# Merge and finish between the two halves of the row addition, in a graph layer kernel

## The chip, the cores and the metric

The kernel runs on one core of one Trainium2 chip. The metric is the time of one execution on the device, in microseconds (us). The engines are TensorE (PE; its weight loads are listed as PEld), VectorE (DVE), ScalarE (ACT), GpSimd (POOL) and SyncE (SP); each works through its own instructions in order and meets the others at semaphores.

## The reference, cut to what matters

One layer of a graph network over N = 6250 nodes and E = 106250 edges, sorted by destination, with H = 128 features:

```python
h   = relu(layernorm(x))
hn  = relu((h - bn_mean) * rsqrt(bn_var + 1e-5) * bn_weight + bn_bias)
msg = relu(hn[src] + edge_attr) + 1e-7
ex  = exp(msg * t - segment_max(msg * t, dst)[dst])
agg = segment_sum(msg * ex / segment_sum(ex, dst)[dst], dst)
y   = (agg + hn) @ W1 + b1
y   = relu(layernorm(y) * ln_weight + ln_bias) @ W2 + b2
out = x + h + y
```

So for every edge a row `hn[src]` is fetched from DRAM and added to the edge's own row; per destination there is a maximum, a sum of exponentials and a weighted sum; and then a two-layer network works on the nodes.

## The kernel before, in words

The rows `hn` and `x + h` are made first and stored to DRAM. Then the edges are worked through in 56 chunks of 15 tiles of 128 edges (the last one has 6 tiles). A chunk's destinations lie in one window of 128 nodes, so a chunk ends in a window of results.

For chunk k the order is:

1. POOL gathers the 15 tiles of rows, one indirect DMA each (L510), into one of three row buffers; SP has loaded the edge rows (L370).
2. DVE adds both in two instructions (L819), tiles 0 to 7 and tiles 8 to 14; the two halves are `c.halves`. Each raises `s_add` by one.
3. ACT applies the relu to each half (L579) and scales it to logits (L586).
4. PE transposes the logits (L993), DVE runs a forward (L795) and a backward (L802) segmented maximum over them, and `carry_gap` (L808) compares with the last chunk.
5. PE transposes back and subtracts (L1004, L1006, `gap`, in four groups), ACT takes exponentials (L597, one per group), and DVE weights the messages in two halves (L824).
6. DVE builds the one-hot matrix (L786), and PE sums by destination with 30 matmuls (L1013, L1015).
7. ACT copies the sums into the table (L604); DVE merges the column that this chunk shares with the last one (L830, `merge`).
8. DVE divides (L841 to L847, `aggregate`) and adds `hn` (L852, `mlp_input`). PE has transposed the window of `hn` (L1023) into the PSUM tile `PM`. PE does the first layer (L1027, L1028), ACT copies it out (L611), DVE takes its moments (L856 and on), ACT normalises, PE transposes (L1032, L1033), ACT activates (L640), PE projects (L1037 to L1039).
9. DVE adds the window of `x + h` to the projection in `PM` (L878, `finish`), and SP stores it (L443).

This is a software pipeline. In one turn of the loop, DVE works at four chunks: it scans chunk c, adds the rows of n = c + 1, merges and aggregates m = c - 1, and finishes w = c - 2. The order on each engine is written out by hand in a function `turn`. DVE's is: forward scan, backward scan, carry gap, addition of n, merge of m, finish of w, aggregation of m, one-hot of n, weighting (first half), moments, weighting (second half), moments.

These places wait for what the change touches. ACT's relu of each half waits for `s_add` (L579). POOL waits for both halves of chunk k - 3 before it gathers chunk k into the same buffer (L507). The first instruction of `aggregate` waits for the merge's own semaphore `s_mrg`. PE's L1023 writes into `PM` and so waits for `s_res`, which the finish raises; on PE it stands between the second and the third group of `gap`, so groups 3 and 4, the hidden layer and the transposes of chunk n stand behind it. SP waits for `s_res` before it stores the window, and the loads of the next windows and of the next `cap` row stand behind that on SP's queue. The next sums on PE wait for `s_mrg`. The merge waits for ACT's table copy (L604) and factor (L591), the finish for the projection (L1039) and for the store of two windows before.

Of the kernel before, what the change touches and what calls it, by code (L numbers as in the profile page):

```python
# [42 lines left out]
def build(nc, x, src, dst, ea, bn_w, bn_b, bn_m, bn_v, t_in, W1, b1, ln_w, ln_b, W2, b2, out):  # L43
# [5 lines left out]
    with ctx:  # L49
# [234 lines left out]
        def wait_count(eng, s, n):  # L284

            if not isinstance(n, int) or n > 0:
                eng.wait_ge(s, n)
# [5 lines left out]
        def of(t, k):  # L293

            return t[0:1, k:k + 1] if isinstance(k, int) else t[0:1, bass.ds(k, 1)]
# [399 lines left out]
        def _(v):  # L695
# [86 lines left out]
            def onehot(c):  # L782
                wait_count(v, s_sum, c.k - 1)
                d = dl[:, c.k, :] if c.peeled else dl[:, bass.ds(c.k, 1), :].rearrange("p a j -> p (a j)")
                n = c.tiles
                v.tensor_tensor(OH[:, c.par, 0:n, :], iotaP.rearrange("p (a n) -> p a n", a=1).to_broadcast([P, n, P]),  # L786
                                d[:, 0:n].rearrange("p (j a) -> p j a", a=1).to_broadcast([P, n, P]), ALU.is_equal).then_inc(s_oh, 1)

            def forward_scan(c):
                v.wait_ge(s_capr[c.u % CAPS], 16 * c.rounds(CAPS))  # L790
                v.wait_ge(s_zT, c.k + 1)
                caps = cap[:, c.u % CAPS, :]
                before = Mb[:, 1 - c.par, CE - 1:CE]
                n = c.edges
                v.tensor_tensor_scan(zM[:, 0:n], caps[:, 0:n], zM[:, 0:n],  # L795
                                     before, ALU.min, ALU.max).then_inc(s_fwd, 1)

            def backward_scan(c):
                caps = cap[:, c.u % CAPS, :]
                v.wait_ge(s_fwd, c.k + 1)  # L800
                n = c.edges
                v.tensor_tensor_scan(Mb[:, c.par, 0:n][:, ::-1], caps[:, 1:n + 1][:, ::-1], zM[:, 0:n][:, ::-1],  # L802
                                     -BIG, ALU.min, ALU.max).then_inc(s_scan, 1)

            def carry_gap(c):
                v.wait_ge(s_scan, c.k + 1)
                before = Mb[:, 1 - c.par, CE - 1:CE]
                v.scalar_tensor_tensor(carry[:, c.slot:c.slot + 1], cap[:, c.u % CAPS, 0:1], before, Mb[:, c.par, 0:1],  # L808
                                       ALU.min, ALU.subtract).then_inc(s_gap, 1)

            def add_rows(c):
                v.wait_ge(s_g[c.slot], 16 * (T * c.rounds(SLOTS) - (T - c.tiles)))
                if c.last:
                    v.wait_ge(s_tail, 16 * 3)
                else:
                    v.wait_ge(s_ea[c.slot], 16 * c.rounds(SLOTS))
                v.sem_inc(s_turn_dve, 1)
                for a, b in c.halves:
                    v.tensor_tensor(S[:, c.msg, a:b, :], S[:, c.msg, a:b, :], S[:, c.row, a:b, :], ALU.add).then_inc(s_add, 1)  # L819

            def weight(c, n):
                for a, b in c.halves[n:n + 1]:
                    v.wait_ge(s_exp, c.k * GROUPS + -(-b // 4))
                    v.tensor_tensor(S[:, c.msg, a:b, :], S[:, c.msg, a:b, :], ex[:, c.par, a:b, :], ALU.mult).then_inc(s_p, 1)  # L824

            def merge(c, nb):
                v.wait_ge(s_mcp, c.k + 1)
                v.wait_ge(s_fac, c.k + 1)
                wait_count(v, s_mrg, c.k)
                v.scalar_tensor_tensor(tab[:, :, bass.ds(nb, 1)], tab[:, :, bass.ds(nb, 1)], fac[:, c.slot:c.slot + 1],  # L830
                                       dn[:, :, 0:1], ALU.mult, ALU.add).then_inc(s_mrg, 1)

            def wait_own(s, n):

                v.wait_ge(s, n)
                v.sem_inc(s_turn_dve, 1)

            def aggregate(w, base):

                D = tab[:, 0, bass.ds(base, P)]  # L840
                v.tensor_scalar(oT[:, 0, :], D, 1e-16, None, ALU.add).then_inc(s_den, 1)  # L841
                v.scalar_tensor_tensor(oT[:, 2, :], D, SMEPS, tab[:, 1, bass.ds(base, P)], ALU.mult, ALU.add).then_inc(s_num, 1)
                v.wait_ge(s_den, w + 1)
                v.reciprocal(oT[:, 1, :], oT[:, 0, :]).then_inc(s_rec, 1)
                v.wait_ge(s_num, w + 1)
                v.wait_ge(s_rec, w + 1)
                v.tensor_tensor(oT[:, 2, :], oT[:, 2, :], oT[:, 1, :], ALU.mult).then_inc(s_agg, 1)  # L847

            def mlp_input(w):
                v.wait_ge(s_agg, w + 1)  # L850
                v.wait_ge(s_xT, w + 1)
                v.tensor_tensor(oT[:, 3, :], oT[:, 2, :], PM[:, 0:P], ALU.add).then_inc(s_o, 1)  # L852

            def hidden_stats(w, par):
                v.wait_ge(s_ys, w + 1)
                v.bn_stats(st[:, :], ys[:, par, :]).then_inc(s_st, 1)  # L856

            def hidden_moments(w):
                wait_own(s_st, w + 1)
                wait_count(v, s_rs, w)  # L860
                v.sem_inc(s_turn_dve, 1)
                v.bn_aggr(mv[:, 0:2], st[:, :]).then_inc(s_mv, 1)

            def hidden_guess(w):

                v.wait_ge(s_mv, w + 1)
                v.tensor_scalar(mv[:, 2:3], mv[:, 1:2], LNEPS, None, ALU.add).then_inc(s_ve, 1)
                v.tensor_scalar(mv[:, 6:7], mv[:, 0:1], -1.0, None, ALU.mult)
                v.wait_ge(s_ve, w + 1)
                v.tensor_scalar(mvi[:, 0:1], mv[:, 2:3].bitcast(I32), 1, None, ALU.logical_shift_right).then_inc(s_half, 1)  # L870
                v.tensor_scalar(mv[:, 5:6], mv[:, 2:3], -0.5, None, ALU.mult)
                v.wait_ge(s_half, w + 1)
                v.tensor_scalar(mv[:, 3:4].bitcast(I32), mvi[:, 0:1], -1.0, float(0x5f3759df), ALU.mult, ALU.add).then_inc(s_var, 1)

            def finish(w, par, xb):
                v.wait_ge(s_o2, w + 1)
                wait_count(v, s_out, 16 * (w - 1))
                v.tensor_tensor(res[:, par, :], xw[:, xb, :], PM[:, 0:H], ALU.add).then_inc(s_res, 1)  # L878

            def turn(c):  # L880
                m, w, n = c.back(1), c.back(2), c.back(-1)
                if c.exists():
                    forward_scan(c)
                if m.exists():
                    nb = v.value_load(of(nbi, m.k), min_val=0, max_val=N)
                    base = v.value_load(of(nbc, m.k), min_val=0, max_val=N - P)
                if c.exists():
                    backward_scan(c)
                    carry_gap(c)
                if n.exists():  # L890
                    add_rows(n)
                if m.exists():
                    merge(m, nb)
                if w.exists():
                    finish(w.k, w.par, w.u % XW)
                if m.exists():
                    wait_own(s_mrg, m.k + 1)
                    aggregate(m.k, base)
                    mlp_input(m.k)
                if n.exists():  # L900
                    onehot(n)
                if c.exists():
                    weight(c, 0)
                if m.exists():
                    hidden_stats(m.k, m.par)
                if c.exists():
                    weight(c, 1)
                if m.exists():
                    hidden_moments(m.k)
                    hidden_guess(m.k)  # L910
            v.wait_ge(s_tab0, 1)
            add_rows(Chunk(0, 0))
            onehot(Chunk(0, 0))
            turns(v, turn)

            def general_vector():
# [178 lines left out]
```

## Time and profile before

| | us |
|---|---|
| median of 3 runs | 1213.81 |
| lowest and highest of them | 1208.16, 1215.94 |
| the profiled execution | 1216.01 |
| its span, first to last instruction | 1214.1 |
| DVE busy | 1049.1 (86%) |
| PE busy | 959.7 (79%) |
| POOL busy | 863.1 (71%) |
| ACT busy | 664.6 (55%) |
| mean granted clock of TensorE | 0.961 |

Busy time counts compute and, on POOL, the work of issuing a gather. Waits, branches and semaphore instructions are not in it, nor is the time between two instructions. An engine with a share below the highest can still be the one that never stops. The clock is given as a share of full speed; a value between 0.5 and 1 over a stretch means that TensorE ran at 1.2 GHz in a part of it and at 2.4 GHz in the rest.

### The profile page before, as it was taken

The page shows a single profiled execution, that of the slowest core. Times are in us where ns is not written, and L with a number is a line of the kernel's source. Part 1 is how long each engine was busy: PE and PEld are TensorE (multiplying, and loading weights), DVE is VectorE, ACT ScalarE, POOL GpSimd, SP SyncE. Part 2 cuts the span into 40 slices and gives each one's busy share as a digit, 9 for nine tenths or more (in the row PEclk, how much of TensorE's full clock was granted, in tenths as well). Part 3 has the DMA queues.
Part 4 walks back from the last instruction along what each step waited for, and adds up shares of the span by engine and source line. Part 5 has one row for each costly group of instructions (what it writes and reads, how often), then busy time and mean ns, then how long its engine had stood idle before and what let it go on. Part 6 is the DMA issues. An engine that isn't in the chain of part 4 may idle for free.

```text
span 1214.1 us, 20941 instructions
## 1 busy us (share of the span) xinstructions
PE 959.7 (79%) x6180; PEld 754.1 (62%) x6180; DVE 1049.1 (86%) x1388; ACT 664.6 (55%) x1472; POOL 863.1 (71%) x859
## 2 busy tenths in 40 slices
PE   0117997987888888988888888888898879888984
PEld 0015766675767666766757576666677567766772
DVE  7536998998998989989989899898999879998972
ACT  7613555555565656555555555555555555655553
POOL 3477777777777777777777777777777777777600
PEclk9999899999999999999999999999899989998996
DMA  9953354545454444545454545445454544453400
GB/s 246 303 146 104 104 145 121 145 122 146 123 160 138 127 139 127 142 124 142 126 144 123 151 118 152 137 125 139 125 139 125 143 121 137 126 158 107 123 23 7
DMA packets 175179, 162.49 MB, mean 134 GB/s; under 512 B 20007, under 2 KB 151099, under 8 KB 175147
## 3 DMA queue, kind: packets, MB, share of 16 engines
q1 hardware_dynamic: 147971, 104.40, 29.5%
q0 software_dynamic: 27168, 57.73, 18.3%
q8 instruction: 12, 0.20, 0.1%
q14 instruction: 20, 0.16, 0.0%
q10 hardware_dynamic: 8, 0.00, 0.0%
HBM read 148.55 MB, written 10.29 MB: 131 GB/s over the span
## 4 chain that ended last, share of the span: by engine, by line
PE 28%; POOL 20%; DVE 19%; issue 13%; ACT 12%; DMA 7%; ACTq 1%; DVEq 1%; POOLq 0%; SPq 0%
POOL S L510 19%; PE DN L1013 7%; PE DN L1015 7%; DMA S<-hn_rows,gidx 6%; DVE zM L795 5%; PE MT L1006 5%; DVE MM L802 5%; ACT MM L586 4%; DVE S L819 3%; PE zM L993 3%; PE MT L1004 3%; ACT S L579 3%; ACT tab L535 1%; DVE OH L786 1%; ACT ex L597 1%
## 5 line engine op out<-in xcount | busy, mean ns | idle before, releaser
L510 POOL DMA_INDIRECT S<-hn_rows,gidx x831 | 842.0, 1013 | 268.0 <-issue 248.7
L1013 PE MATMUL DN<-OH,ex 128*128 128x128 f32 x1662 | 327.9, 280 | 1.9 <-DVE S L824 1.9
L1015 PE MATMUL DN<-OH,S 128*128 128x128 f32 x1662 | 326.2, 279 | 0.0
L1013 PEld LDWEIGHTS DN<-OH,ex 128*128 128x128 f32 x1662 | 258.4, 196 | 3.7 <-DVE S L824 3.2
L1015 PEld LDWEIGHTS DN<-OH,S 128*128 128x128 f32 x1662 | 257.5, 196 | 0.0
L795 DVE TENSOR_TENSOR_SCAN zM<-cap,MM,zM 128x1920 f32<-128x1920 bf16 (+1 forms) x56 | 234.0, 4179 | 12.9 <-PE zM L993 10.4
L802 DVE TENSOR_TENSOR_SCAN MM<-cap,zM 128x1920 f32<-128x1920 bf16 (+1 forms) x56 | 230.2, 4111 | 1.9
L1006 PE MATMUL MT<-MM,negI 128*128 128x512 f32 (+1 forms) x444 | 229.4, 600 | 0.0
L597 ACT ACTIVATE ex<-MT 128x512 f32<-128x512 f32 x222 | 121.3, 567 | 159.6 <-PE MT L1006 159.6
L993 PE MATMUL zM<-ident,MM 128*128 128x128 f32 x831 | 121.5, 291 | 87.4 <-ACT MM L586 87.1
L819 DVE TENSOR_TENSOR S<-S 128x1024 f32<-128x1024 f32 (+1 forms) x112 | 123.7, 1146 | 72.8 <-DMA S<-hn_rows,gidx 49.9
L993 PEld LDWEIGHTS zM<-ident,MM 128*128 128x128 f32 x831 | 94.6, 147 | 122.2 <-ACT MM L586 61.1
L1004 PEld LDWEIGHTS MT<-ident,MM 128*128 128x128 f32 x831 | 103.5, 147 | 88.9 <-issue 62.4
L1004 PE MATMUL MT<-ident,MM 128*128 128x128 f32 x831 | 138.5, 289 | 11.7 <-DVE MM L802 11.6
L640 ACT ACTIVATE h<-PM,lncol 128x128 f32<-128x128 f32 x112 | 45.2, 453 | 170.6 <-PE PM L1033 167.7
L824 DVE TENSOR_TENSOR S<-S,ex 128x1024 f32<-128x1024 f32 (+1 forms) x112 | 127.1, 1135 | 1.2 <-ACT ex L597 1.2
L579 ACT ACTIVATE S<-S 128x1024 f32<-128x1024 f32 (+1 forms) x112 | 105.6, 988 | 35.9 <-DVE S L819 35.9
L586 ACT ACTIVATE MM<-S,tcol 128x1024 f32<-128x1024 f32 (+1 forms) x112 | 122.3, 1093 | 0.0
L786 DVE TENSOR_TENSOR OH<-zM,dstT 128x1920 f32<-128x1920 f32 (+1 forms) x56 | 119.3, 2130 | 0.0
L1006 PEld LDWEIGHTS MT<-MM,negI 128*128 128x128 f32 x444 | 71.6, 203 | 0.0
L626 ACT ACTIVATE nr<-nr,c,mv 128x1 f32<-128x1 f32 x168 | 65.0, 387 | 5.6
L1037 PE MATMUL PM<-w2s,h 128*128 128x128 f32 x112 | 27.9, 332 | 50.2 <-ACT h L640 50.2
(109 smaller groups left out, 835.7 us busy)
## 6 DMA issues: line engine op xcount, KB each, us to landing
S<-in_edge_attr SPq DMA_DIRECT2D x55, 960.0 KB
cap<-cap_row SPq DMA_DIRECT2D x56, 480.2 KB, 4.0
S<-hn_rows,gidx POOLq DMA_INDIRECT x831
xw<-xh_rows SPq DMA_DIRECT2D x56, 64.0 KB
hw<-hn_rows SPq DMA_DIRECT2D x56, 64.0 KB, 1.9
out_rows<-res SPq DMA_DIRECT2D x56, 64.0 KB
S<-in_x SPq DMA_DIRECT2D x8, 384.0 KB, 5.9
hn_rows<-MM SPq DMA_DIRECT2D x8, 384.0 KB
```

Of the source, the lines that this page charges most:

```text
L510: gp.indirect_dma_start(S[:, c.row, j, :], None, hn_dram[:, :], bass.IndirectOffsetOnAxis(ap=gidx[:, c.slot, j:j + 1], axis=0)).then_inc(s ...
L579: act.activation(S[:, c.msg, a:b, :], S[:, c.msg, a:b, :], ACT.Relu).then_inc(s_relu, 1)
L586: act.activation(Z[:, c.par, a * P:b * P], S[:, c.msg, a:b, :].rearrange(tiles_flat), ACT.Copy, scale=tcol[:, 0:1]).then_inc(s_z, 1)
L597: act.activation(ex[:, c.par, a:b, :].rearrange(tiles_flat), MT[g % 2][:, 0:(b - a) * P], ACT.Exp, scale=-1.0).then_inc(s_exp, 1)
L795: v.tensor_tensor_scan(zM[:, 0:n], caps[:, 0:n], zM[:, 0:n], before, ALU.min, ALU.max).then_inc(s_fwd, 1)
L802: v.tensor_tensor_scan(Mb[:, c.par, 0:n][:, ::-1], caps[:, 1:n + 1][:, ::-1], zM[:, 0:n][:, ::-1], -BIG, ALU.min, ALU.max).then_inc(s_scan, 1)
L819: v.tensor_tensor(S[:, c.msg, a:b, :], S[:, c.msg, a:b, :], S[:, c.row, a:b, :], ALU.add).then_inc(s_add, 1)
L993: ins = pe.transpose(zM[:, j * P:(j + 1) * P], Z[:, c.par, j * P:(j + 1) * P], ident[:, :])
L1004: pe.matmul(m[:, (j - a) * P:(j - a + 1) * P], Mb[:, c.par, j * P:(j + 1) * P], ident[:, :], is_transpose=True, start=(j == a), stop=False ...
L1006: pe.matmul(m[:, 0:(b - a) * P], negI[:, :], Z[:, c.par, a * P:b * P], start=False, stop=True, skip_group_check=True).then_inc(s_mT, 1)
L1013: pe.matmul(DN[:, 0:P], ex[:, c.par, j, :], OH[:, c.par, j, :], start=(j == 0), stop=(j == c.tiles - 1), skip_group_check=True)
L1015: ins = pe.matmul(DN[:, P:2 * P], S[:, c.msg, j, :], OH[:, c.par, j, :], start=False, stop=(j == c.tiles - 1), skip_group_check=True)
```

## The change

`add_rows` is split: the waits for the gathered rows and for the edge rows become a function `rows_landed`, and `add_rows(c, n)` adds one half. In `turn`, the merge and the finish now stand between the two halves. The first addition, ahead of the loop, keeps both halves together. Nothing else is changed on any engine.

```diff
-            def add_rows(c):
+            def rows_landed(c):
                 v.wait_ge(s_g[c.slot], 16 * (T * c.rounds(SLOTS) - (T - c.tiles)))
                 if c.last:
                     v.wait_ge(s_tail, 16 * 3)
                 else:
                     v.wait_ge(s_ea[c.slot], 16 * c.rounds(SLOTS))
                 v.sem_inc(s_turn_dve, 1)
-                for a, b in c.halves:
+
+            def add_rows(c, n):
+                for a, b in c.halves[n:n + 1]:
                     v.tensor_tensor(S[:, c.msg, a:b, :], S[:, c.msg, a:b, :], S[:, c.row, a:b, :], ALU.add).then_inc(s_add, 1)
...
                 if n.exists():
-                    add_rows(n)
+                    rows_landed(n)
+                    add_rows(n, 0)
                 if m.exists():
                     merge(m, nb)
                 if w.exists():
                     finish(w.k, w.par, w.u % XW)
+                if n.exists():
+                    add_rows(n, 1)
                 if m.exists():
                     wait_own(s_mrg, m.k + 1)
                     aggregate(m.k, base)
...
             v.wait_ge(s_tab0, 1)
-            add_rows(Chunk(0, 0))
+            rows_landed(Chunk(0, 0))
+            add_rows(Chunk(0, 0), 0)
+            add_rows(Chunk(0, 0), 1)
             onehot(Chunk(0, 0))
```

## Rows read from the trace of the kernel before

**Rows 1.** The page's costly groups, then the view of line L510 (columns named there).
```profile
L510 POOL DMA_INDIRECT S<-hn_rows,gidx x831 | 842.0, 1013 | 268.0 <-issue 248.7
...
L510 POOL DMA_INDIRECT S<-hn_rows,gidx x831: 940/944/1949, 55.0 to 1149.0; - x167
```

**Rows 2.** List of waits: engine, line, awaited, us in total, times, longest us.
```profile
POOL S L510 <- issue: 248.7, 816, 0.3
...
DVE S L819 <- DMA S<-hn_rows,gidx: 49.9, 15, 4.4
PE PM L1023 <- DVE res L878: 41.7, 13, 4.2
...
DVE st L856 <- ACT ys L611: 23.7, 21, 2.9
```

**Rows 3.** Timeline of an ordinary turn: start us, duration us, engine, line, operation.
```profile
630.35 0.48 PE L1039 MATMUL PM<-b2s,ones_row 1*128 1x128 f32 x2
...
630.61 2.23 DVE L819 TENSOR_TENSOR S<-S 128x1024 f32<-128x1024 f32 x2
...
631.20 1.45 POOL L510 DMA_INDIRECT S<-hn_rows,gidx  x1 [0.30 <-issue]
...
632.75 0.21 DVE L830 SCALAR_TENSOR_TENSOR tab<-tab,fac,DN 128x2 f32 x1
632.88 0.28 DVE L878 TENSOR_TENSOR res<-xw,PM 128x128 f32<-128x128 f32 x1
...
633.20 0.23 DVE L841 TENSOR_SCALAR oT<-tab 128x128 f32 x1
...
634.11 1.89 ACT L579 ACTIVATE S<-S 128x1024 f32<-128x1024 f32 x2
...
637.21 1.22 DVE L824 TENSOR_TENSOR S<-S,ex 128x1024 f32<-128x1024 f32 x1
...
637.95 1.28 POOL L510 DMA_INDIRECT S<-hn_rows,gidx  x1 [0.30 <-issue]
...
638.67 1.08 DVE L824 TENSOR_TENSOR S<-S,ex 128x896 f32<-128x896 f32 x1
...
639.54 1.03 POOL L510 DMA_INDIRECT S<-hn_rows,gidx  x1 [0.30 <-issue]
```

**Rows 4.** Timeline of a turn in which DVE waited for gathered rows.
```profile
605.37 0.94 POOL L510 DMA_INDIRECT S<-hn_rows,gidx  x1 [0.30 <-issue]
605.38 0.38 SPq L370 DMA_DIRECT2D S<-in_edge_attr  x1
...
611.05 2.23 DVE L819 TENSOR_TENSOR S<-S 128x1024 f32<-128x1024 f32 x2 [3.77 <-DMA S<-hn_rows,gidx]
...
613.32 0.28 DVE L878 TENSOR_TENSOR res<-xw,PM 128x128 f32<-128x128 f32 x1
...
613.75 0.30 PE L1023 MATMUL PM<-ident,hw 128*128 128x128 f32 x1 [3.64 <-DVE res L878]
...
619.89 0.43 DVE L856 BATCH_NORM_STATS2 st<-ys 128x6 f32<-128x256 f32 x1 [1.04 <-ACT ys L611]
```

**Rows 5.** Window sums of three turns: busy us by engine, PE clock, DMA share, GB/s.
```profile
598.61:622.01 23.40, 18.12 (x113) 13.91 (x112) 18.26 (x23) 11.49 (x26) 17.91 (x19) 0.93 0.43 122
382.39:404.40 22.01, 16.87 (x115) 13.07 (x113) 18.12 (x23) 11.47 (x25) 16.83 (x18) 1.00 0.46 127
640.36:658.78 18.42, 16.30 (x113) 13.01 (x112) 18.12 (x23) 11.07 (x25) 14.16 (x15) 1.00 0.51 141
```

**Rows 6.** The chain of waits at the end of an ordinary turn: start us, us, what.
```profile
657.76 0.99 PE zM L993 x7
...
658.78 4.23 DVE zM L795
```

**Rows 7.** Timeline around the last addition that waited for gathered rows.
```profile
1107.12 2.23 DVE L819 TENSOR_TENSOR S<-S 128x1024 f32<-128x1024 f32 x2 [3.84 <-DMA S<-hn_rows,gidx]
...
1114.46 1.29 POOL L510 DMA_INDIRECT S<-hn_rows,gidx  x1 [0.30 <-issue]
...
1117.30 1.69 POOL L510 DMA_INDIRECT S<-hn_rows,gidx  x1 [0.30 <-issue]
```

## The prediction

> **What bounds the kernel now.** The first view is the page's list of costly groups. Its largest busy group on POOL is the row gather of L510, 831 issues in 842.0 us, mean 1013 ns, and beside it the view of that one line gives the spread: 940 ns at least, 944 in the median, the first at 55.0 us and the last at 1149.0 [rows 1]. The list of waits is second. In it POOL's idle time before gathers is 248.7 us in 816 pieces, none over 0.3 us, so that is the spacing between two issues and no wait for anybody [rows 2]. From 55.0 us on POOL issues without a break, and 831 x (0.944 + 0.305) = 1038 us of its 1095 are fixed. The other 831 x (1013 - 944) ns = 57 us are stretched gathers. DVE, busier by share (86%), is the engine that stands still for POOL: 49.9 us in 15 waits before the addition L819 [rows 2]. So DVE runs a turn in about 18.4 us, POOL needs (1038 + 57) / 55.4 = 19.8 us for a chunk's 15 gathers, and every third or fourth turn DVE waits for rows.
>
> What stretches a gather is seen in an ordinary turn [rows 3]. The gather that starts at 631.20, inside the first half of the addition, takes 1.45 us, 0.51 more than the median, so it is let go at 631.71. The first half ends at about 631.84 (the pair ends at 632.84, the second half takes 1.0 of it). The gather of 637.95 takes 1.28 and is let go at 638.29, 0.14 us before the first weighting (637.21 + 1.22) ends; that of 639.54 takes 1.03 and is let go at 639.63, 0.12 before the second ends. I read: a gather that starts while L819 or L824 runs is held until 0.13 us before that instruction's end, once per gather. That is 0.51 + 0.34 + 0.09 = 0.94 us a turn. With it a turn holds exactly 14 gathers: 14 x 1.249 + 0.9 = 18.4. POOL is thus locked to DVE in ordinary turns and falls back by one gather in each.
>
> The third view, the window sums, shows three turns, from forward scan to forward scan [rows 5]: an ordinary one (18.42), one in which DVE waited for rows with TensorE's clock at 1.00 (22.01), and one with it at 0.93 (23.40). In the ordinary one the chain of waits goes through PE: the last transposes end at 657.76 + 0.99 = 658.75, and the scan starts at 658.78 [rows 6]. PE and ACT are about as long a loop there as DVE.
>
> **The change part by part.** It moves two DVE instructions, L830 and L878, from behind the second half of the addition to before it. None is added, and no DMA is issued by DVE. The waits for gathers and for edge rows stay ahead of the first half.
>
> (a) Are the moved ones ready? In the ordinary turn the first half ends at 631.84. The projection that the finish needs ends at 630.35 + 0.48 = 630.83 [rows 3], a margin of 1.0 us. In turns after a slow clock that margin goes, but there the scan waits for PE anyway. Cost 0, bound +0.3 us in some ten turns.
>
> (b) DVE's own turn. Merge to finish starts 0.13 us apart, with nothing to wait for; finish to the aggregate's first (L841) 0.32 apart, with the wait for the merge's own semaphore between [rows 3]. Now the second half fills that wait. I put it 0.20 behind the finish: finish 631.88, second half 632.08 to 633.16, L841 0.09 before its end at 633.07, against 633.20. That saves 0.13 us a turn; with spacings of 0.13 and 0.32 it saves 0.20 or 0.01.
>
> (c) The second half lands 0.32 us later. ACT's relus start at 634.11 [rows 3] and reach the second half about 0.95 later; covered by 1.9 us. If that cover went, ACT would start late by at most 0.3.
>
> (d) The gathers, next to the addition. The one released at 631.71 is followed at 632.96, and the second half now runs to 633.16, so it is held until 633.03: +0.07. In exchange the next holds come earlier: the gather that met the first weighting at 637.95 would come at 638.02 and be let go at 638.16 instead of 638.29. The turn's sum is 0.51 + 0.07 + 0.14 + 0.09 = 0.81: what DVE saves, POOL saves, and 14 gathers remain. Here a rule of the Trainium skill bears on the case. SBUF — State Buffer, "Who interferes with whom", says that a DVE instruction with two SBUF inputs contends with a GpSimd instruction that reads SBUF, and that the pair is locked for a whole instruction. The two halves are then two locks with a gap between, which speaks against the change; the trace agrees with a hold up to one instruction's end, not to the pair's.
>
> (e) But PE's loop takes 18.42 in an ordinary turn [rows 5, 6], and it isn't shortened. After one or two turns DVE waits for the transposes instead. Of 0.13 x 42 ordinary turns = 5.5 us I keep a third, -2 us; bounds 0 and -5.5.
>
> (f) The finish earlier. In a turn with late rows PE stands 3.64 us at L1023, which needs the finish [rows 4]; 41.7 us in 13 such turns [rows 2]. The addition starts at 611.05, the finish at 613.32; it would start at 612.3, 1.0 us earlier, and PE at 612.7. Everything behind it moves: gap groups, hidden layer, ys. DVE's wait of 1.04 us at 619.89 [rows 4] goes, and the turn gets about 1.05 us shorter. This isn't time off the end: POOL keeps its pace, and DVE meets the next late rows a turn sooner (every third instead of every fourth). What stays is a smaller stretch: the two weightings stood 2.6 us apart in these turns, so both could hold a gather fully, as at 1114.46 (1.29) and 1117.30 (1.69, or 0.75 lost) [rows 7]. Together again they cost 0.35 to 0.45. I take 0.25 us off in each of 14 turns, -3.5; bounds: none, and 0.75 in each, -10.5. The stores of the result and the window loads behind them on SP's queue go out up to 1 us earlier in these turns. The edge load (605.38) is tied to the sums and not moved; a last gather issued beside it at 605.37 landed for 611.05, 5.7 us later [rows 4].
>
> (g) The end. The last late addition starts at 1107.12 [rows 7], 107 us before the end of the span, and its turn gets 1.05 us shorter; a later late turn may take some back. -1, bounds +2 and -2.
>
> **Sum.** -2 - 3.5 - 1 = -6.5 us. The profiled execution took 1216.01 us (span 1214.1 and 1.9 around it): 1209.5. The median of the runs shown, 1213.81, is 2.2 below it: **1207.5**. This case's own range is 1203 to 1212.
>
> **Rivals.**
> *The gain counts in full.* If DVE's and PE's loop, not POOL, set the pace, 14 late turns would each give 1.05 us, and a part of them 1.4 more where TensorE's clock no longer falls (23.40 at 0.93 against 22.01 at 1.00) [rows 5]: 14.7 + 4 x 1.4 = 20, off 1213.8 is 1194; with (e)'s upper bound it is near 1190. The same side is reached by POOL's stretch falling from 57 to 42 us: 1198. For it: 41.7 us of waits at L1023. Against it: POOL has no gap at all. The Trainium skill, TensorE: Matmul & The Clock Gate, "HAM oscillation — how this bites in real kernels", holds that idle gaps of PE bring the slow clock; by that the drops, and with them their share of this rival, would become fewer. Chance 0.15, 1190 to 1202.
> *Hidden altogether.* POOL's stretch stays 57 us, the chip's scatter remains: 1213.8, 1211 to 1216. For it: POOL's unbroken row. Chance 0.22.
> *Slower: gathers are held twice at the addition.* The place is the released gather's successor, 1.249 us after the first half lets go. The second half ends 1.32 us after the first by (b), 1.44 with the wide spacing. It costs if that distance is well over 1.25 and the weightings don't give it back: 0.19 x 56 = 10.6 us, less the tail: 1213.8 + 7 = 1221, and up to 1229 if the moved instructions hold gathers too (0.13 us a turn, one spacing). For it: the two weightings stand 1.32 apart, end to end, and the second does hold again, by 0.09 [rows 3]. Against it: the lock gives back in (d). Chance 0.13.
>
> **How the numbers follow.** Forecast 0.50, in full 0.15, hidden 0.22, slower 0.13. The range 1197 to 1220 leaves out about half of the first and half of the last rival, and the far ends of the sum. About 1% (12 us) can be told from no change: faster than 1201.7 holds most of the first rival and 0.03 of the forecast, 0.16; slower than 1225.9 a third of the last and little else, 0.05; within 0.79.
>
> **What would show it.** (b): L841 follows the second half by -0.1 us and comes 0.13 sooner after the addition's start. (d): in ordinary turns four stretched gathers instead of three, the new one by under 0.1. (e): more waits of L795 on L993. (f): waits of PE at L1023 fall from 3.6 us to about 2.6 each while the count of DVE's waits on gathers rises over 15; POOL still has only its 0.3 us gaps and its mean gather falls from 1013 to about 1005 ns. If POOL shows gaps, or the mean gather moves by more than 20 ns, or DVE's waits on gathers vanish, the account of the bound is wrong.

## The result, and the profile after

The kernel after takes 1196.37 us in the median of 6 runs (1195.39 to 1198.52), the kernel before 1213.36 in 6 runs of the same series (1208.16 to 1218.89). The ratio is 0.9876, with a 95% interval of 0.9853 to 0.9899: 17 us faster. The profiled executions are 20.2 us apart (1216.01 and 1195.77). The prediction had 1207.5 and a range down to 1197, so the result lies just outside it: the way was right, and the size was taken for 6 us where it was 17. Among the kernels further down, two of the seven runs of "finish first, two waits" were in a slower state (1222.62 and 1223.63), and its time is the median of the other five.

The page of the kernel after, its header and POOL's group, and the list of waits for the places of [rows 2] (engine, line, awaited, us in total, times, longest us). Lines moved: the addition is L821, the finish L880, the window transpose L1030, the weighting L826.

```profile
span 1193.9 us, 20941 instructions
...
L510 POOL DMA_INDIRECT S<-hn_rows,gidx x831 | 825.5, 993 | 267.9 <-issue 252.3
...
POOL S L510 <- issue: 252.3, 828, 0.3
...
DVE S L821 <- DMA S<-hn_rows,gidx: 53.1, 19, 3.8
...
PE PM L1030 <- DVE res L880: 29.7, 16, 2.7
...
DVE st L858 <- ACT ys L611: 10.1, 9, 2.9
DVE zM L795 <- PE zM L1000: 7.7, 6, 3.7
```

Against [rows 1, 2]: POOL still has no gap over 0.3 us, and its busy time fell from 842.0 to 825.5 us. The last gather now ends at 1133.3 and not 1149.9, so 16.6 of the 20.2 us between the profiles are POOL's unbroken row. The other 3.6 lie behind its end. The spacings between the gathers come to 252.9 us in both runs (the row from its first start, at 55.0 before and 54.8 after, to its last end, less the busy time), so the row got shorter by the duration of its gathers alone. DVE waits for rows more often (19 against 15 times).

The timeline of the kernel after, an ordinary turn, to be laid beside [rows 3]:

```profile
661.28 1.23 DVE L821 TENSOR_TENSOR S<-S 128x1024 f32<-128x1024 f32 x1
661.73 1.59 POOL L510 DMA_INDIRECT S<-hn_rows,gidx  x1 [0.30 <-issue]
662.42 0.21 DVE L832 SCALAR_TENSOR_TENSOR tab<-tab,fac,DN 128x2 f32 x1
662.55 0.28 DVE L880 TENSOR_TENSOR res<-xw,PM 128x128 f32<-128x128 f32 x1
662.74 1.09 DVE L821 TENSOR_TENSOR S<-S 128x896 f32<-128x896 f32 x1
...
663.63 1.02 POOL L510 DMA_INDIRECT S<-hn_rows,gidx  x1 [0.30 <-issue]
663.75 0.22 DVE L843 TENSOR_SCALAR oT<-tab 128x128 f32 x1
...
667.76 1.21 DVE L826 TENSOR_TENSOR S<-S,ex 128x1024 f32<-128x1024 f32 x1
668.69 1.10 POOL L510 DMA_INDIRECT S<-hn_rows,gidx  x1 [0.30 <-issue]
```

The second half follows the finish by 0.19 us, and L843 follows it with no wait. From the addition's start to the first weighting it is 6.48 us, where it was 637.21 - 630.61 = 6.60 [rows 3]. The gather at the second half is stretched by 0.08 (1.02 against 0.944), the one at the first weighting by 0.16 in this turn and 0.13 in most, where it was 0.34.

**Where the stretch went.** For each gather longer than 0.944 us I took the excess from the timeline and put it down to the addition or weighting that ran at its start, leaving out single holds of under about 0.02 us. Sums over the run, in us:

| kernel | first half of the addition | second half | first weighting | second weighting | stretch in all |
|---|---|---|---|---|---|
| before | 23.8 | 5.6 | 20.4 | 7.7 | 57.5 |
| after | 22.6 | 4.2 | 7.5 | 6.7 | 41.1 |

Of the 16.4 us, 12.9 went at the first weighting, an instruction that starts 6.5 us after the addition and isn't touched by the edit. By kind of turn: before, 12 late turns held 1.21 us of stretch each and 41 ordinary ones 0.98 (40 us together); after, 15 late turns 0.77 and 38 ordinary ones 0.73 (28 us). A late turn is one in which the addition waited over 1 us for gathered rows. The first turns of the pipeline are left out of these counts.

The same timelines can be sorted by how many gathers start in a turn, from forward scan to forward scan. Of 51 turns (without the first two and the last two), these are the ones that hold exactly 14 gathers, and the rest, which hold 13 or 15 to 18:

| kernel | turns of 14 gathers | stretch in each | in all | other turns | stretch in each | in all |
|---|---|---|---|---|---|---|
| before | 30 | 0.97 | 29.2 | 21 | 1.21 | 25.3 |
| after | 29 | 0.81 | 23.5 | 22 | 0.68 | 15.0 |

So about a third of the gain (5.7 us) is in the turns of 14 gathers, 0.16 us in each, and 10.3 us are in the others. In a turn of 14 gathers that repeats, the stretch is tied to the turn's length: it is the length less 14 x 1.249 = 17.49 us. A turn of 18.20 us in the kernel after holds 0.72, one of 18.34 before holds 0.85. At the first weighting these turns lost 7.2 us less, and 2.6 more at the second half of the addition and the second weighting together. The other turns lost 5.1 us less at the first weighting and gave none of it back.

The 5.6 us at the second half before and the 4.2 after are not the same thing. Before, they are mostly whole holds of gathers that just missed the first half. The timeline of the kernel before, such a case:

```profile
570.52 2.25 DVE L819 TENSOR_TENSOR S<-S 128x1024 f32<-128x1024 f32 x2
571.76 1.83 POOL L510 DMA_INDIRECT S<-hn_rows,gidx  x1 [0.30 <-issue]
```

The gather comes 1.24 us after the addition's start and loses 0.89. After, the place where it would come is the gap with merge and finish in it. The timeline of the kernel after, a late turn:

```profile
973.73 1.23 DVE L821 TENSOR_TENSOR S<-S 128x1024 f32<-128x1024 f32 x1 [3.08 <-DMA S<-hn_rows,gidx]
974.89 0.94 POOL L510 DMA_INDIRECT S<-hn_rows,gidx  x1 [0.30 <-issue]
975.20 1.08 DVE L821 TENSOR_TENSOR S<-S 128x896 f32<-128x896 f32 x1
975.43 0.30 PE L1030 MATMUL PM<-ident,hw 128*128 128x128 f32 x1 [1.87 <-DVE res L880]
```

It comes 1.16 us after the start, in front of the second half, and takes 0.94: nothing lost. PE was released by the finish 1.7 us after the addition's start (2.7 before [rows 4]).

### The profile page after: what moved, and what is told of

It reads as the page before. It is cut to its first block, busy times and chain, and to the rows that moved or that the text cites. A ratio compares the mean times of both kernels' runs of the same rounds, so it can differ in the third digit from the quotient of the medians.

```text
span 1193.9 us, 20941 instructions
## 1 busy us (share of the span) xinstructions
PE 944.0 (79%) x6180; PEld 740.4 (62%) x6180; DVE 1043.8 (87%) x1388; ACT 666.7 (56%) x1472; POOL 846.7 (71%) x859
## 3 DMA queue, kind: packets, MB, share of 16 engines
q0 software_dynamic: 27168, 57.73, 17.4%
## 4 chain that ended last, share of the span: by engine, by line
POOL 61%; issue 22%; PE 5%; DVE 4%; ACT 4%; DMA 3%; POOLq 1%; ACTq 0%; DVEq 0%; SPq 0%
POOL S L510 60%; ACT tab L535 1%; DMA S<-hn_rows,gidx 1%; PE DN L1020 1%; PE DN L1022 1%; DMA hn_rows<-MM 1%; DVE zM L795 1%; PE MT L1013 1%; DVE MM L802 1%; DVE S L826 0%; ACT S L579 0%; DVE S L821 0%; PE MT L1011 0%; POOL MM L494 0%; ACT MM L541 0%
## 5 line engine op out<-in xcount | busy, mean ns | idle before, releaser
L510 POOL DMA_INDIRECT S<-hn_rows,gidx x831 | 825.5, 993 | 267.9 <-issue 252.3
L1013 PE MATMUL MT<-MM,negI 128*128 128x512 f32 (+1 forms) x444 | 222.0, 583 | 0.0
L821 DVE TENSOR_TENSOR S<-S 128x1024 f32<-128x1024 f32 (+1 forms) x112 | 128.0, 1145 | 75.4 <-DMA S<-hn_rows,gidx 53.1
L1000 PE MATMUL zM<-ident,MM 128*128 128x128 f32 x831 | 118.4, 286 | 85.9 <-ACT MM L586 85.1
L1000 PEld LDWEIGHTS zM<-ident,MM 128*128 128x128 f32 x831 | 91.8, 144 | 120.5 <-issue 62.2
L1011 PEld LDWEIGHTS MT<-ident,MM 128*128 128x128 f32 x831 | 100.4, 143 | 92.4 <-issue 67.1
L1011 PE MATMUL MT<-ident,MM 128*128 128x128 f32 x831 | 133.5, 281 | 11.1 <-DVE MM L802 10.6
L640 ACT ACTIVATE h<-PM,lncol 128x128 f32<-128x128 f32 x112 | 45.3, 454 | 163.2 <-PE PM L1040 157.2
L826 DVE TENSOR_TENSOR S<-S,ex 128x1024 f32<-128x1024 f32 (+1 forms) x112 | 127.1, 1134 | 0.1
L1013 PEld LDWEIGHTS MT<-MM,negI 128*128 128x128 f32 x444 | 68.8, 196 | 0.0
```

The source lines that it names most:

```text
L510: gp.indirect_dma_start(S[:, c.row, j, :], None, hn_dram[:, :], bass.IndirectOffsetOnAxis(ap=gidx[:, c.slot, j:j + 1], axis=0)).then_inc(s ...
L1000: ins = pe.transpose(zM[:, j * P:(j + 1) * P], Z[:, c.par, j * P:(j + 1) * P], ident[:, :])
L1011: pe.matmul(m[:, (j - a) * P:(j - a + 1) * P], Mb[:, c.par, j * P:(j + 1) * P], ident[:, :], is_transpose=True, start=(j == a), stop=False ...
L1013: pe.matmul(m[:, 0:(b - a) * P], negI[:, :], Z[:, c.par, a * P:b * P], start=False, stop=True, skip_group_check=True).then_inc(s_mT, 1)
```

## The experiments

All times are medians of 5 rounds (3 for the two with PSUM; "after" is the pair of the result), beside runs of the kernel before on the same chip (1210.7 to 1213.1 in the three series). The stretch and its places are worked out as above; "distance" is the shortest from an addition's start to the first weighting, "shortest turn" that from one addition's start to the next, both in us and read from the timelines. Small differences between kernels of different series are better read from the ratios.

| kernel | us | ratio to before | stretch | at the additions | at the weightings, first + second | distance | shortest turn |
|---|---|---|---|---|---|---|---|
| before | 1213.4 | | 57.5 | 29.4 | 20.4 + 7.7 | 6.59 | 18.33 |
| after | 1196.4 | 0.9876 | 41.1 | 26.8 | 7.5 + 6.7 | 6.45 | 18.20 |
| PE released late | 1198.1 | 0.9899 | 39.6 | 24.6 | 7.1 + 7.4 | 6.45 | 18.19 |
| finish alone between | 1215.6 | 1.0049 | 59.2 | 23.3 | 28.3 + 7.7 | 6.78 | 18.52 |
| merge alone between | 1196.5 | 0.9898 | 38.6 | 21.0 | 11.0 + 6.2 | 6.45 | 18.19 |
| memset on POOL | 1210.8 | 1.0006 | 45.3 | 30.2 | 8.1 + 6.6 | | |
| spacer ahead of the weighting | 1211.5 | 0.9997 | 56.9 | 26.9 | 17.4 + 12.4 | 6.65 | 18.39 |
| spacer behind the weighting | 1203.2 | 0.9913 | 44.0 | 31.5 | 7.5 + 5.0 | 6.45 | 18.38 |
| before, addition from PSUM | 1203.3 | 0.9922 | 47.5 | 0 | 39.1 + 8.0 | | |
| after, addition from PSUM | 1196.2 | 0.9876 | 36.7 | 0 | 31.2 + 5.2 | | |
| smaller pieces | 1205.7 | 0.9943 | 44.4 | 26.5 | 17.8 together | | |
| finish first | 1197.9 | 0.9879 | 39.1 | 28.9 | 3.5 + 4.1 | 6.25 | 18.36 |
| two waits | 1207.4 | 0.9958 | 52.6 | 37.9 | 7.7 + 5.5 | | |
| finish first, two waits | 1205.5 | 0.9937 | 57.7 | 38.8 | 12.2 + 3.7 | | |

My theory after the result was the one of step (f), that PE's early release did it. The first four runs were made to test that.

**PE released late.** PE's window transpose also waits for the second half of the addition.

```diff
                 if m.exists():
+                    if n.exists():
+                        pe.wait_ge(s_add, 2 * n.k + 2)
                     hn_transpose(...)
```

> The kernel after, with one more wait: PE's window transpose (the instruction that waits for the finish) also waits for the second half of the addition, so PE is let go about as late after the addition's start (2.7 us) as in the kernel before, while DVE's order stays the new one. Theory A: the early release of PE in the turns with late rows is what shortens them (21.6 us on average against 23.2), keeps TensorE's clock up (10 of 12 such turns had a slow stretch before, 4 of 15 after) and so lowers the stretch of POOL's gathers (57.5 us before, 41.1 after). Then most of the gain goes: 1207 to 1212 us, slow clock stretches back to about 18, stretch over 50 us. Rival B: DVE's own order (0.13 us a turn saved, the gathers held at other places) makes the gain: stays at 1196 to 1199, stretch near 41 us.

1198.08 us, ratio 0.9899 (0.9873 to 0.9926). The list of waits of this kernel shows that the edit did what it says, PE again standing long at L1030:

```profile
PE PM L1030 <- DVE S L821: 38.4, 16, 4.6
```

That is near the 41.7 us of before [rows 2], and the gain is there all the same; the stretch is 39.6 us. Theory A, 1207 to 1212 us, falls, and rival B's 1196 to 1199 holds. The early finish is not what makes the kernel faster.

**The finish alone between the halves**, the merge behind the second half.

> Only the finish stands between the halves; the merge is behind the second half, directly ahead of the aggregation that waits for it. Theory A: PE is released as early as in the kernel after, so nearly the whole gain stays: 1196 to 1201 us; DVE pays the wait on the merge's own semaphore (0.1 to 0.2 us a turn) again, which shows only where PE isn't the slower loop. Rival B: the hidden wait behind the merge is the gain; then this is no faster than before, 1209 to 1214.

1215.56 us, ratio 1.0049 (1.0030 to 1.0068): slower than before, by 6 us by the ratio. Theory A, 1196 to 1201, is missed; rival B had "no faster than before", and its range ended at 1214. The timeline:

```profile
650.93 1.23 DVE L821 TENSOR_TENSOR S<-S 128x1024 f32<-128x1024 f32 x1 [3.39 <-DMA S<-hn_rows,gidx]
...
653.27 0.21 DVE L832 SCALAR_TENSOR_TENSOR tab<-tab,fac,DN 128x2 f32 x1
653.72 0.23 DVE L843 TENSOR_SCALAR oT<-tab 128x128 f32 x1 [0.24 <-DVE tab L832]
...
657.73 1.21 DVE L826 TENSOR_TENSOR S<-S,ex 128x1024 f32<-128x1024 f32 x1
658.26 1.50 POOL L510 DMA_INDIRECT S<-hn_rows,gidx  x1 [0.30 <-issue]
```

With nothing between merge and aggregation they start 0.45 us apart, the first weighting comes 6.80 us after the addition, and the gather that meets it loses 0.56. The 28.3 us there are the largest of the table of the kernels with this addition. So the covered wait behind the merge matters. That it matters through the place of the weighting is a reading here, and the two spacers below test it.

**The merge alone between the halves**, the finish behind the second.

> Only the merge stands between the halves; the finish follows the second half. Theory A: PE waits for the finish as before in turns with late rows, little gain: 1207 to 1213 us, over 15 slow clock stretches. Rival B: the merge's wait is covered by the second half and the finish, 0.1 us or more a turn saved in DVE, and the gathers meet the weightings at another phase: 1197 to 1203.

1196.45 us, ratio 0.9898 (0.9874 to 0.9921), where theory A had 1207 to 1213 and rival B 1197 to 1203: the whole gain within the two intervals, with the finish late as before. The gain rests on the merge's place, and the finish between the halves can be left out.

**A memset on POOL** ahead of each chunk's gathers, in the kernel after.

```diff
+                wait_count(gp, s_tax, c.k)
                 gp.sem_inc(s_turn_gp, 1)
+                gp.memset(tax[:, :], 0.0).then_inc(s_tax, 1)
                 for j in range(c.tiles):
```

> The kernel after, with one more instruction on POOL ahead of each chunk's gathers: a memset of a scratch tile of 128x256, about 0.3 us with its issue up to 0.5 us. If POOL's unbroken row of gathers sets the pace, 56 of them add 15 to 28 us less what the stretch gives back: 1207 to 1222 us. If DVE's and PE's loops set the pace, as the rival 'counts in full' had it, the time stays within 3 us of the kernel after.

1210.78 us, 14.4 more than the kernel after. The memset takes 0.33 us, 56 times 18.4, and the gathers are stretched by 4.2 more; 7.8 us less of spacing are in the row. It ends at 1148.1, 14.8 later than the 1133.3. POOL sets the pace: what is put on it comes out at the end.

**A spacer ahead of the first weighting.** This was chosen after the first four: the kernel after with nothing undone, and one small DVE instruction ahead of the one-hot.

```diff
+                if m.exists():
+                    spacer(m.k)      # tensor_scalar, 128x128, PSUM to SBUF
                 if n.exists():
                     onehot(n)
```

> The kernel after, with one more small DVE instruction (128x128, read from PSUM) between the aggregation and the one-hot. It puts 0.13 to 0.2 us back between the addition's start and the first weighting (6.61 us in the kernel before, 6.48 after, 6.80 with the finish alone between the halves). Theory C, after the first runs: that distance alone decides how long the gather that meets the first weighting is held (0.35 us before, 0.13 after, 0.53 with the finish alone; 20.4, 7.5 and 28.3 us in the whole run), and POOL carries it to the end. Then 0.15 to 0.2 us times 53 come back there: 1204 to 1209 us, stretch 48 to 52 us, though nothing of the change itself is undone. Rival: the gain is in the covered wait as time of DVE, or in the gap between the halves; the spacer then costs DVE's 0.15 us only where DVE is the slower loop, 1196 to 1200.

1211.50 us, ratio 0.9997 (0.9979 to 1.0015): 0.19 us a turn takes back all of the gain. The timeline, in a late turn, with the weighting 6.66 us after the addition:

```profile
670.57 1.23 DVE L823 TENSOR_TENSOR S<-S 128x1024 f32<-128x1024 f32 x1 [3.97 <-DMA S<-hn_rows,gidx]
...
677.23 1.22 DVE L828 TENSOR_TENSOR S<-S,ex 128x1024 f32<-128x1024 f32 x1
677.99 1.26 POOL L512 DMA_INDIRECT S<-hn_rows,gidx  x1 [0.30 <-issue]
```

The gather at the first weighting loses 0.32 (0.13 after, 0.34 before [rows 3]). The stretch is 56.9 us. Theory C had the direction, but time and stretch are both beyond what it gave (1204 to 1209, 48 to 52): 9.9 us more are lost at the first weighting and 5.7 at the second, of which it said nothing. The rival (1196 to 1200) is excluded.

**A spacer behind the second weighting**, three instructions of 128x1, in the same kernel.

> The kernel after, with three tiny DVE instructions (128x1) behind the second weighting, about as long together (0.2 to 0.3 us) as the one that brought the whole gain back when it stood ahead of the first weighting. Here the distance from the addition to the weightings stays 6.48 us. Theory C (that distance sets how long gathers are held): the holds at the first weighting stay near 7.5 us in all and the time rises by 5 us at most, 1196 to 1202. Rival D (any 0.2 us of DVE time in a turn costs POOL the same, because 14 gathers are tied to an ordinary turn): 1207 to 1213.

1203.19 us, ratio 0.9913 (0.9887 to 0.9939). It lengthens DVE's shortest turn to 18.38 us, by 0.18, as the first spacer did by 0.19. The holds at the first weighting stay at 7.5 us as theory C had it, but those at the additions rise from 26.8 to 31.5, and the median is 6.8 us up (4.5 by the ratios), just beyond what C allowed and far from the 11 to 17 of rival D. The timeline shows the weighting and the gather there as in the kernel after:

```profile
766.89 1.22 DVE L828 TENSOR_TENSOR S<-S,ex 128x1024 f32<-128x1024 f32 x1
767.84 1.08 POOL L512 DMA_INDIRECT S<-hn_rows,gidx  x1 [0.30 <-issue]
```

So the same DVE time costs 5 to 7 us behind the weightings and 15.1 ahead of them. The larger part of the first spacer's cost comes with where it stands.

**The addition from PSUM.** Both halves read the one-hot's constant in PSUM in place of the gathered rows, which are thus left out of the sum; all waits are kept. The edit, abridged:

```diff
-  v.tensor_tensor(S[msg a:b], S[msg a:b], S[row a:b], ALU.add)
+  v.tensor_tensor(S[msg a:b], S[msg a:b], iotaP.rearrange(...).to_broadcast([P, b - a, P]), ALU.add)
```

> The kernel before, but both halves of the addition read their second operand from PSUM (the constant of the one-hot) and not the gathered rows, with all waits kept; the gathered rows are thus left out of the sum. If a gather is held only by a DVE instruction with two SBUF inputs, no gather is held at the addition any more: the 29.4 us of stretch there go to under 3. POOL meets the weightings at other phases, so of these 15 to 29 us come off the time: 1184 to 1200. Rival: the hold comes from any long DVE instruction, or from ACT's or a DMA's traffic at that time: the stretch stays near 57, the time near 1211.

> The kernel after with the same replacement of the second operand (gathered rows left out of the sum). 26.8 us of stretch at the addition go. If the whole difference between before and after is made by where gathers meet the two-input instructions, the two kernels with this replacement differ by the first weighting alone, 0.13 us in 53 turns or less: within 8 us of each other, both 1180 to 1200. Rival: the new order is worth its 14 to 17 us also without holds at the addition.

The timeline of the first, an addition of the same length and two gathers that start during it:

```profile
604.49 2.22 DVE L819 TENSOR_TENSOR S<-S,zM 128x1024 f32<-128x1024 f32 x2
605.12 0.94 POOL L510 DMA_INDIRECT S<-hn_rows,gidx  x1 [0.30 <-issue]
606.37 0.94 POOL L510 DMA_INDIRECT S<-hn_rows,gidx  x1 [0.30 <-issue]
...
611.08 1.22 DVE L825 TENSOR_TENSOR S<-S,ex 128x1024 f32<-128x1024 f32 x1
611.36 1.75 POOL L510 DMA_INDIRECT S<-hn_rows,gidx  x1 [0.30 <-issue]
```

No gather is held at the addition, so a hold needs the second operand in SBUF, as I had read it. But little came of it: 1203.31 us (ratio 0.9922, 0.9898 to 0.9947) and 1196.24 (0.9876, 0.9850 to 0.9902). The first is outside its 1184 to 1200, the second inside. The gather arrives at the weighting at another phase and loses 0.81 there; the first weighting takes 39.1 us instead of 20.4, and 31.2 instead of 7.5. The lock of the turns of 14 gathers accounts for that: a turn of 18.33 us has 18.33 - 17.49 = 0.84 to lose, and with no hold at the addition the weightings take it. Taking 27 us of holds away from the kernel after took 4.4 off its stretch and nothing that can be measured off its time. The two kernels still differ, by 7 us with neither holding at the addition.

**Smaller pieces.** Addition and weighting in instructions of at most four tiles.

> The kernel after, with each half of the addition and of the weighting done in two instructions of four tiles or fewer (eight where there were four), the semaphore raised by the last of a half. A gather is let go at the end of the instruction that holds it, so the mean hold halves: stretch from 41 to about 20 to 27 us. DVE pays 4 x 0.06 to 0.1 us a turn, 0.25 to 0.4. If POOL sets the pace, the time falls to 1180 to 1192. Rival: DVE's longer turn (18.4 to 18.8) is now the slower loop, or a gather is held over the boundary of two such instructions: 1196 to 1210.

1205.70 us, 9 slower than the kernel after, where 1180 to 1192 was expected; it is inside the rival's range. The stretch rose to 44.4 us in place of falling to 20 to 27, since more gathers were held, if shorter; and DVE met a stop that the other kernels hardly have. The list of waits of this kernel:

```profile
DVE zM L795 <- issue: 23.0, 8, 3.5
...
DVE S L825 <- DMA S<-hn_rows,gidx: 14.1, 6, 3.7
```

Ahead of the forward scan DVE stands 23.0 us in 8 places for nothing that the profile shows (2.7 in the kernel after, 3.6 at most in any other). It waits for rows 6 times instead of 19: here DVE's loop is nearly the slower one. What those stops are stays open.

**Finish first, two waits, and both.** These three looked for a version faster than both kernels. Finish first moves the finish ahead of the first half. Two waits gives the last seven tiles' gathers a semaphore of their own, so that the first half and what stands between don't wait for them. Both edits in one, abridged:

```diff
+                if w.exists():
+                    finish(w.k, w.par, w.u % XW)        # finish first
                 if n.exists():
                     rows_landed(n)                      # two waits: of tiles 0 to 7 alone
                     add_rows(n, 0)
                 if m.exists():
                     merge(m, nb)
-                if w.exists():
-                    finish(w.k, w.par, w.u % XW)        # finish first
                 if n.exists():
+                    rows_behind_landed(n)               # two waits: tiles 8 to 14
                     add_rows(n, 1)
```

> The kernel after, with the finish moved ahead of the first half (it needs no gathered rows); the merge stays between the halves. The addition's start to the first weighting falls from 6.48 to about 6.3 us. In ordinary turns DVE may wait up to 0.3 us for the projection. Theory C: the hold at the first weighting falls from 0.13 to near 0; 0.1 us times 53 or more: 1188 to 1196. Rival D: DVE's turn is as long as before plus the wait for the projection, so 1196 to 1203.

> The kernel after, with a semaphore of its own for the last seven tiles' gathers: the first half of the addition waits for its own eight tiles only, and merge and finish no longer wait for the late rows. Seven gathers take 8.7 us, so the first half is never late; in turns with late rows DVE does 1.9 us of its work ahead of the wait. POOL keeps the pace, so the gain is bounded by the stretch and the end: 1188 to 1196 us. Rival: in late turns the halves now stand 3 us apart, so a gather can be held fully at each, and the distance to the weighting is the second half's: 1196 to 1206.

> Both of the last two together. By theory C the gains add: 1182 to 1194. By rival D and the fuller holds in late turns: 1196 to 1206.

Finish first: 1197.91 us (0.9879, 0.9850 to 0.9907), the same as the kernel after. The distance fell to 6.25 and the holds at the first weighting to 3.5 us, and the additions took 2.1 more. Its time is outside what theory C gave (1188 to 1196) and inside rival D's (1196 to 1203). Yet its shortest turn is 18.36 us, longer than that of the kernel before, and it is 15 us faster than that. So neither the distance nor the length of the turn tells the time alone. DVE waited for rows only 7 times in it (22.7 us, against 19 times and 53.1 in the kernel after). Two waits: 1207.41 (0.9958, 0.9937 to 0.9978), 11 slower and 1 beyond the rival's range. Its timeline in a late turn shows what the rival of its expectation described:

```profile
528.49 1.22 DVE L829 TENSOR_TENSOR S<-S 128x1024 f32<-128x1024 f32 x1
529.14 1.39 POOL L511 DMA_INDIRECT S<-hn_rows,gidx  x1 [0.30 <-issue]
...
531.63 1.09 DVE L829 TENSOR_TENSOR S<-S 128x896 f32<-128x896 f32 x1 [1.60 <-DMA S<-hn_rows,gidx]
...
532.08 1.47 POOL L511 DMA_INDIRECT S<-hn_rows,gidx  x1 [0.30 <-issue]
```

The halves stand 3.1 us apart and two gathers are held, by 0.45 and 0.53. At second halves 12.9 us are lost in the run, against 4.2. DVE's waits for rows are not fewer either: 27 of 62.0 us, against 19 of 53.1. Both together: 1205.5 us (ratio 0.9937, 0.9905 to 0.9968) with single runs from 1203.4 to 1213.4. The stretch of 57.7 us in the table is that of the run of 1213.4. None is faster than the kernel after.

## Why the prediction was right or wrong

**The bound** was read rightly. POOL's row is unbroken in every kernel, a memset on it came out at the end (14.4 us), and where the stretch is under 42 us the time is under 1199, where it is over 52 it is over 1205. The mean gather fell to 993 ns, where 1005 was forecast; that is 20 ns down, at the edge of what the prediction would still have taken for its account of the bound.

**(a), (b), (c)** held. The projection is ready; DVE saves 0.13 us from the addition to the weighting; the later second half costs nothing that shows.

**(d)** held in its mechanism and, for the turns that it looked at, in its numbers. The new hold at the second half is 0.08 (predicted 0.07), the hold at the first weighting 0.13 (predicted 0.14), and a turn of 14 gathers lost 0.16 us less (predicted 0.13). Two things it didn't have. In the turns that hold more than 14 gathers the shorter hold at the first weighting is kept in full, 5.1 us of it. And a gather that just misses the first half lost 0.9 us and then 0.6 at the weighting, in 6 turns of the kernel before; in the kernel after it mostly slips through.

**(e) is the step that failed first**, and with it the size of (f), below. (e) let PE's loop of 18.42 us take back two thirds of (d)'s 5.5 us, down to -2. Nothing was taken back: the turns of 14 gathers lost 5.7 us less. In the run after, three turns in a row by the window sums (columns as in [rows 5]) are

```profile
925.30:943.50 18.20, 16.07 (x111) 12.78 (x110) 17.95 (x23) 11.13 (x25) 13.93 (x15) 1.00 0.50 142
943.50:961.99 18.49, 16.36 (x114) 13.07 (x113) 18.10 (x24) 11.11 (x26) 14.22 (x15) 1.00 0.48 140
961.99:983.34 21.35, 17.21 (x114) 13.06 (x114) 18.02 (x22) 11.53 (x25) 16.17 (x18) 1.00 0.46 131
```

I read them so: a late turn gives PE a start over DVE, so the turn behind it can run at DVE's own 18.20 us; then comes one near PE's loop, and then the next late turn is there. From forward scan to forward scan nine turns took 18.20 or 18.21, eight of them right behind a turn in which DVE had waited for rows. Before, none took less than 18.33 but the last one of the run. And the forecast sign, more waits of the forward scan on the transposes, came out the other way: 6 waits of 7.7 us instead of 11 of 10.4. I took a steady state for turns that never get to it. All turns that weren't late together, those of 15 gathers among them, lost 0.25 us less of stretch each, 12 us in all with their smaller number, where I had 2.

**(f)** had its facts right and its worth wrong. PE's wait at the window transpose did fall (longest 2.7 us, 4.2 before) and late turns got shorter and more frequent, 0.44 us of stretch less in each (14.5 to 11.6 us in all). But with PE released late again the gain stayed, so none of it hangs on the early finish, to within 3 us. The -3.5 us, the prediction's largest term, were given to the wrong half of the edit; of the two moved instructions, the merge alone brings all of the gain and the finish alone costs 2 to 6. The turns that do not hold 14 gathers, the late ones among them, gave 10.3 us: 5.1 at the first weighting, 2.3 at the second, and 2.9 at the two halves of the addition. That is near the term's bound of -10.5, but not by its mechanism.

**(g)** had -1 us behind the last late turn; measured, 3.6 us of the profiles' difference lie behind POOL's last gather. The sum has a slip of its own that changes nothing: 1213.81 - 6.5 is 1207.3, not 1207.5.

**The rivals.** The result lies nearest to the second half of the first rival, "POOL's stretch falling from 57 to 42 us: 1198", which shared its chance of 0.15 with a mechanism (DVE's and PE's loop setting the pace) that the memset on POOL speaks against. The slower rival, gathers held twice at the addition, happened as a hold of 0.08 in 47 turns and was outweighed; its real form appeared in the two-waits kernel.

**What stays open.** In a turn of 14 gathers the trade is plain: the stretch is the turn's length less 17.49 us, so a hold avoided at one place is paid at the next, and only DVE's time counts. How much a shorter hold is worth in the other turns was seen and not derived. The two spacers, each just under 0.2 us a turn, cost 15.1 us ahead of the weighting and 4.5 to 6.8 behind it, and finish first gained nothing from a still shorter distance. How often DVE meets late rows, and with how many gathers in between, changes with every edit, and no run holds it fixed.

## What to carry to other kernels

Where a descriptor-issuing engine never pauses, look for what stretches its instructions, and find for each the instruction of the other engine that holds it: 0.13 us a turn on another engine's program was worth 17 us of 1213 here, because it also moved long two-input instructions against the issuing rhythm. First see whether the two engines are locked, a fixed number of issues to a turn: there a hold that is removed comes back elsewhere, and only the turn's length counts. Cost such an edit over a whole period of the two engines, late turns included, and not in one steady turn. When one edit moves two instructions, test each alone before believing which of them pays.

## What the runs showed of the hardware

A gather (indirect DMA of 128 rows, issued by POOL in 0.944 us) that starts while DVE runs an addition or weighting with two SBUF operands (128x896 or 128x1024) is held until 0.11 to 0.13 us before that instruction ends, up to 1.0 us. That is so of every hold of over 0.03 us at an addition or weighting in the traces of the two kernels, 147 before and 187 after. A gather that starts before such an instruction is not held: of 114 and 107 such gathers in the two kernels none lost more than 0.013 us. With one operand in PSUM there is no hold (0.94 us inside a 2.22 us addition). The Trainium skill, SBUF — State Buffer, "Who interferes with whom", says that such an instruction contends with a GpSimd instruction that reads SBUF and one with a single SBUF input, outside the two-port modes, does not; the PSUM runs agree. The lock "for the whole instruction", which the prediction drew on in (d), stands there in the line on DVE's two-port modes; here the hold ended 0.11 to 0.13 us before the two-input instruction did. What I had not expected is how little it brings to remove holds at one place: 26.8 us of them gone from the additions, 4.4 us of stretch gone in all.

The granted clock of TensorE was at its lower level (1.2 GHz) for a part of 10 of 12 late turns before (mean of the turn 0.86 to 0.93) and of 4 of 15 after (0.92). In these turns PE stood at the window transpose for 2.8 to 4.2 us before and for 0.6 to 2.7 us after. With PE released late it was 7 of 10 and with the merge alone 7 of 9, in kernels as fast as the kernel after: the slow stretches went with PE's longer waits, and the gain did not need them to go.
